# Rotary position products in a transformer layer: a partition shuffle in place of the exchanged projections, in batches 1 to 3

### Which function is being tuned?

```python
x = x + attn(layernorm(x), W_q, W_k, W_v, W_o)
x = x + ffn(layernorm(x), w_gate, w_up, w_down)   # (silu(gate) * up) @ down
# in attn:
Q = X @ W_q.T; K = X @ W_k.T; V = X @ W_v.T       # then split into heads of 8
def _rope(Xh, cos, sin):
    x0 = Xh[..., 0::2]
    x1 = Xh[..., 1::2]
    r0 = cos * x0 - sin * x1
    r1 = sin * x0 + cos * x1
    return jnp.stack((r0, r1), axis=-1).reshape(Xh.shape)
scores = jnp.einsum('bhqd,bhkd->bhqk', _rope(Qh, cos, sin), _rope(Kh, cos, sin)) * DH ** (-0.5)
# causal mask, softmax, times V, then @ W_o.T
```

### What does the change do?

For the q and k of batches 1 to 3 the projections with exchanged weight rows are no longer made. VectorE's `stream_shuffle` reads the plain projection from its PSUM bank once more, exchanges neighbouring partitions and writes the second slice of `rot`; GpSimd multiplies this slice by signed sin in place and then adds the two. The shuffle of q moves from position 4 to 3 in VectorE's program. TensorE's waits ahead of reuses of the two `misc` banks are adapted. Batch 0 keeps both projections.

```diff
@@ -67,11 +50,11 @@
 
 
 PE_AT = {"max_T": 1,
-         "q": 2, "q_swap": 4, "o_T1": 7, "on_T": 9, "w_o": 12,
-         "k": 4, "k_swap": 5, "xn2_T": 8, "gate0": 11, "up0": 13,
+         "q": 2, "o_T1": 7, "on_T": 9, "w_o": 12,
+         "k": 4, "xn2_T": 8, "gate0": 11, "up0": 13,
          "gate1": 4, "up1": 6, "gate2": 8, "up2": 12,
          "down0": 4, "down1": 4, "down2": 6, "down3": 8, "o_T0": 9}
-DVE_AT = {"q": 2, "q_swap": 4, "norm1": 7, "add_x": 13, "spread": 13,
+DVE_AT = {"q": 2, "q_swap": 3, "norm1": 7, "add_x": 13, "spread": 13,
           "means": 1, "k": 4, "centre0": 4, "centre1": 6, "k_swap": 5, "gate0": 12, "up0": 13,
           "gate1": 6, "up1": 7, "gate2": 13, "up2": 13,
           "add_y": 8, "norm0": 13}
@@ -176,6 +159,7 @@
         clear_done, mp, mask_done = sem("clear_done"), sem("mp"), sem("mask_done")
         split = [sem("split_q"), sem("split_k")]
         va_done, rs1_done, rs2_done = sem("va_done"), sem("rs1_done"), sem("rs2_done")
+        sin_done = sem("sin_done")
         MASKS = 5
         CLEARED = 9
         MP, SPLIT = 4, 5
@@ -323,10 +307,12 @@
                                 pe.wait_ge(onat_done, 2 * b - 1)
                             if g == 1 and first:
                                 pe.wait_ge(rot_done, 4 * (b + 1) + 2)
+                                pe.wait_ge(mtc_done, u)
                             if g == 1 and not first:
                                 pe.wait_ge(x2_done, b)
                             if g == 2 and first:
                                 pe.wait_ge(rot_done, 4 * (b + 1) + 4)
+                                pe.wait_ge(mtc_done, u)
                             if g == 3 and first:
                                 pe.wait_ge(vc_done, B - 1)
                             if g >= 2 and not first:
@@ -340,38 +326,26 @@
                         if g == 0 and not last:
                             if p == PE_AT["q"]:
                                 project(b + 1, 0)
-                            if p == PE_AT["q_swap"]:
-                                pe.wait_ge(mtc_done, u + 1)
-                                project(b + 1, 1)
                         if g == 0 and not first:
                             if p == PE_AT["o_T1"]:
                                 if not last:
-                                    pe.wait_ge(rot_done, 4 * (b + 1) + 1)
+                                    pe.wait_ge(rot_done, 4 * (b + 1) + 2)
                                 o_T(b - 1, 1)
                             if p == PE_AT["on_T"]:
                                 on_T(b - 1)
                             if p == PE_AT["w_o"]:
-                                if last:
-                                    pe.wait_ge(mtc_done, u + 1)
-                                else:
-                                    pe.wait_ge(rot_done, 4 * (b + 1) + 2)
+                                pe.wait_ge(mtc_done, u + 1)
                                 w_o(b - 1)
                         if g == 1 and not last:
                             if p == PE_AT["k"]:
                                 project(b + 1, 2)
-                            if p == PE_AT["k_swap"]:
-                                pe.wait_ge(mtc_done, u + 1)
-                                project(b + 1, 3)
                         if g == 1 and not first:
                             if p == PE_AT["xn2_T"]:
                                 if not last:
-                                    pe.wait_ge(rot_done, 4 * (b + 1) + 3)
+                                    pe.wait_ge(rot_done, 4 * (b + 1) + 4)
                                 xn2_T(b - 1)
                             if p == PE_AT["gate0"]:
-                                if last:
-                                    pe.wait_ge(mtc_done, u + 1)
-                                else:
-                                    pe.wait_ge(rot_done, 4 * (b + 1) + 4)
+                                pe.wait_ge(mtc_done, u + 1)
                                 pe.wait_ge(x2tc_done, b)
                                 gate_up(b - 1, 0, 0)
                             if p == PE_AT["up0"]:
@@ -561,9 +535,16 @@
 
             def rotate(b, n):
 
-                dve.wait_ge(proj_done, 4 * b + n + 1)
-                if n % 2 == 0 and not (isinstance(b, int) and b == 0):
+                if isinstance(b, int) and b == 0:
+                    dve.wait_ge(proj_done, n + 1)
+                elif n % 2 == 0:
                     dve.wait_ge(split[n // 2], SPLIT * (b - 1) + 1)
+                    dve.wait_ge(proj_done, 4 + 2 * (b - 1) + n // 2 + 1)
+                else:
+
+                    dve.stream_shuffle(rot[:, n, :], m_b[PROJ_BANK[n - 1]][:, :],
+                                       [p ^ 1 for p in range(32)]).then_inc(rot_done, 1)
+                    return
                 dve.tensor_tensor(rot[:, n, :], m_b[PROJ_BANK[n]][:, :], cos if n % 2 == 0 else sin,
                                   ALU.mult).then_inc(rot_done, 1)
 
@@ -923,6 +904,8 @@
                     wait(rot_done, 4 * b + 2 * w + 2)
                     if not (isinstance(b, int) and b == 0):
                         wait(done, n)
+                    pool.tensor_tensor(rot[:, 2 * w + 1, :], rot[:, 2 * w + 1, :], sin, ALU.mult).then_inc(sin_done, 1)
+                    wait(sin_done, 2 * (b - 1) + w + 1)
                     pool.tensor_tensor(q, rot[:, 2 * w, :], rot[:, 2 * w + 1, :], ALU.add).then_inc(done, 1)
                 if stage == 1:
                     wait(done, n + 2)
```

### What does the profiler show before the change?

One profiled execution on the slowest core, in us unless ns is written; L12 is line 12 of the kernel. 1 busy time (PEld: TensorE's weight loads), 2 busy tenths in 40 slices (PEclk: granted clock), 3 DMA queues, 4 the chain that ended last, 5 costly groups with the idle time before them and its releaser, 6 DMA issues.

```text
span 260.5 us, 4932 instructions
## 1 busy us (share of the span) xinstructions
PE 226.4 (87%) x1582; PEld 111.4 (43%) x1582; DVE 178.7 (69%) x364; ACT 126.0 (48%) x260; POOL 99.3 (38%) x194
## 2 busy tenths in 40 slices
PE   7284779999679999799799999798999999998785
PEld 2132244343315454344255363434463543555365
DVE  2948689987526687968547688768577786832564
ACT  4012715574805565475517382738075645647231
POOL 7717012965400429461402275643113524044110
PEclk9759999999959999999979999999999999999999
DMA  6602583032800070307401343037013400001001
GB/s 205 215 0 45 129 151 42 9 117 87 162 3 2 2 127 2 122 3 192 57 4 40 75 53 123 0 125 123 2 40 73 56 6 1 1 4 40 3 0 40
DMA packets 16650, 16.16 MB, mean 62 GB/s; under 512 B 1752, under 2 KB 15288, under 8 KB 16632
## 3 DMA queue, kind: packets, MB, share of 16 engines
q1 hardware_dynamic: 16632, 15.93, 26.2%
HBM read 8.59 MB, written 6.95 MB: 60 GB/s over the span
## 4 chain that ended last, share of the span: by engine, by line
PE 52%; DMA 15%; DVE 11%; ACT 7%; issue 6%; POOL 6%; SPq 2%; DVEq 0%; ACTq 0%; POOLq 0%
PE o L229 13%; DMA kx<-k_scr 10%; PE nat L202 8%; PE st L215 6%; PE nat L197 6%; PE misc L257 5%; ACT pT L752 4%; DVE xn L533 4%; PE misc L298 3%; PE misc L246 3%; DMA k_scr<-parts 3%; PE misc L290 3%; DVE m_row L511 3%; POOL pT L916 2%; POOL parts L932 1%
## 5 line engine op out<-in xcount | busy, mean ns | idle before, releaser
L511 DVE TENSOR_REDUCE m_row<-nat 128x1 f32<-128x512 f32 (+3 forms) x176 | 109.5, 640 | 41.8 <-PE nat L202 39.8
L752 ACT ACTIVATE pT<-st 128x512 f32<-128x512 f32 x160 | 86.2, 604 | 44.9 <-PE st L215 44.5
L916 POOL TENSOR_SCALAR_AFFINE_SELECT pT<-pT 128x512 f32<-128x512 f32 (+1 forms) x80 | 41.3, 543 | 73.5 <-ACT pT L752 73.4
L202 PE MATMUL nat<-kx,qx 128*128 128x512 bf16 (+3 forms) x256 | 64.5, 304 | 0.0
L215 PE MATMUL st<-qx,kx 128*128 128x512 bf16 (+3 forms) x256 | 56.5, 300 | 2.0 <-ACT pT L752 1.0
L197 PE MATMUL nat<-mask,ident 128*128 128x128 bf16 (+2 forms) x176 | 43.8, 249 | 11.7 <-DMA kx<-k_scr 6.7
L229 PE MATMUL o<-pT,v_aug 128*32 128x256 f32 (+3 forms) x512 | 49.6, 464 | 0.7 <-POOL pT L916 0.7
L197 PEld LDWEIGHTS nat<-mask,ident 128*128 128x128 bf16 x176 | 17.0, 97 | 62.9 <-DVE m_row L511 27.3
L215 PEld LDWEIGHTS st<-qx,kx 128*128 128x128 bf16 x256 | 22.6, 98 | 19.1 <-issue 8.8
L202 PEld LDWEIGHTS nat<-kx,qx 128*128 128x128 bf16 x256 | 23.8, 98 | 8.7 <-issue 1.0
L257 PE MATMUL misc<-xnT,w_proj 128*128 128x512 f32 (+1 forms) x32 | 19.2, 706 | 0.8 <-ACT xnT L756 0.8
(11 more groups left out here) (107 smaller groups left out, 220.5 us busy)
## 6 DMA issues: line engine op xcount, KB each, us to landing
qx<-q_scr SPq DMA_DIRECT2D x7, 384.0 KB
kx<-k_scr SPq DMA_DIRECT2D x7, 384.0 KB
q_scr<-parts SPq DMA_DIRECT2D x3, 384.0 KB, 2.4
k_scr<-parts SPq DMA_DIRECT2D x3, 384.0 KB, 2.6
x_sb<-in_x SPq DMA_DIRECT2D x1, 768.0 KB, 7.2
q_scr<-parts SPq DMA_DIRECT2D x3, 256.0 KB, 2.7
k_scr<-parts SPq DMA_DIRECT2D x3, 256.0 KB, 2.9
out<-x SPq DMA_DIRECT2D x3, 256.0 KB, 2.4
```

The lines of the kernel that those rows point to most:

```text
L202: mm = pe.matmul(o3[:, a, :], qx[:, h, P * j:P * j + P], kx[:, h, 0:w], start=False, stop=True, skip_group_check=True)
L511: dve.reduce_max(m_row[:, g % 2, NB * a0 + j:NB * (a0 + n - 1) + j + 1:NB], nat_b[NAT_SEQ[g * NN + i]][:, 0:n * w].rearrange("p (a k) -> p ...
L752: act.activation(pT[:, g % 2, i, 0:w], st_b[ST_SEQ[g * NS + i]][:, 0:w], ACT.Exp, scale=SCALE).then_inc(exp_done, 1)
L916: pool.affine_select(out=v, in_=v, compare_op=ALU.is_ge, fill=0.0, base=0, pattern=[[0, hi - lo], [1, P]], channel_multiplier=-1).then_inc ...
```

### How long did it take before?

| | |
|---|---|
| median of 3 runs | 263.35 us (261.52 to 264.35) |
| span of the profiled execution | 260.5 us |
| TensorE matmuls (PE) busy | 226.4 us (87%), 1582 instructions |
| VectorE (DVE) busy | 178.7 us (69%) |
| ScalarE (ACT) busy | 126.0 us (48%) |
| GpSimd (POOL) busy | 99.3 us (38%) |
| row maxima, DVE L511 | 109.5 us in 176 |
| projections, PE L257 | 19.2 us in 32 instructions |
| multiplications by cos and sin, DVE L567 | 11.0 us in 16 |
| additions of the two, POOL L926 | 7.6 us in 6 |
| chain that ended last, by engine | PE 52%, DMA 15%, DVE 11%, ACT 7%, POOL 6% |

### What was expected?

TensorE was taken as busiest (87%), coupled to VectorE through row maxima where the change acts. Terms +1.3 +1.3 -0.7 gave about +1.9 us on 263.35 us, with slack 264.8 us; 8 in 10 between 260.5 and 268.0 us.

### What happened to the run time?

The edit cost 1.7% of the run time.

The changed kernel takes 266.43 us (median of 4 runs, 266.07 to 268.2) where the kernel before takes 262.76 us (median of 4, 261.52 to 264.35): 3.7 us more, a ratio of 1.0174 (95% interval 1.0122 to 1.0227). The profiled executions span 264.3 and 260.5 us.

What follows compares the result with a forecast made beforehand.

Steps and rivals of the forecast that it cites:

- +1.3 us for the first batch's k stage: First batch, k stage: GpSimd nearly saturated (11.88 of 14 us), so its added multiplication appears whole, 1.3 us.
- +1.3 us for the k stages of the loop: Two loop batches: second GpSimd operation beside VectorE's centring of xn2, ScalarE's cast waiting too; 0.4 to 0.9 us per batch.
- -0.7 us for the q stages: Group 0, batches 1 to 3's projections: net gain kept from TensorE's dropped products, 0.1 to 0.4 us per batch.
- TensorE's saving turns into waits: Projections of batches 1 to 3: six products, 6.1 us at most; all but 0.7 us returns as waits for row maxima.
- Prices: Per 128x512 operation: VectorE's shuffle costs 0.69 us like the multiplication it replaces; GpSimd's multiplication 1.26 us like its addition.
- The allowance: Ahead of the load of k into kx: some slack, taking about +1.9 us on 263.35 us down to 264.8 us.
- the load of `kx`: End of GpSimd's lengthened chain: this load (6.90 us) stands in the chain of waits and holds up the next batch.

### Why was the prediction right or wrong?

**The outcome.** 264.8 us had been forecast (range 260.5 to 268.0 us), slower by 1.5 us; measured were 266.43 us, slower by 3.7 us (1.7%). The direction and the range held; the size was short by more than half. Of the terms of the sum, +1.3 us for the first batch's k stage came true by luck, +1.3 us for the k stages of the loop was five times too large, and -0.7 us for the q stages became +2.4 us, though TensorE's own part in it was right. That the total stayed in the range owes something to errors of opposite sign.

**Main cause.** GpSimd multiplies 128x512 by sin ahead of its addition (1.27 us each time), and ScalarE's cast of the sum stands in ScalarE's program ahead of exponentials of scores. In group 0 of batch 1 the cast waited 1.34 us instead of 0.51 us; over the kernel its waits for the sum went from 2.5 to 10.2 us. ScalarE executes in order, so exponentials and copies behind the cast came later, score banks stayed occupied and TensorE waited: 3.0 us for exponentials instead of 1.0 us. With the product left out, the six stages that make q and k for batches 1 to 3 took 4.6 us less than in the changed kernel. With the product kept and the casts moved one or two positions later in ScalarE's program, they took 4.2 us less. With the product alone added to the kernel before, it took 267.19 us. The stage lengths are those at full clock. In whole executions the picture is less clear: without the product, three executions took 258.6 to 259.9 us, but seven took 264.1 to 266.7 us, and a trace of the longer kind shows the difference in stretches of lower granted clock. The change's own sum over those stages is +3.9 us at full clock, beside 3.8 us between the two spans; that these agree so well owes something to luck, as outside the stages 3.0 us more at the start and 3.1 us less in groups 2 and 3 cancel.

| six stages, us | length | against before |
|---|---|---|
| kernel before | 75.5 | |
| changed | 79.4 | +3.9 |
| changed, without the product | 74.8 | -0.7 |
| before, with the product added | 81.1 | +5.6 |
| changed, casts later | 75.2 | -0.3 |

(Lengths of groups 0 and 1 of batch 0, plus twice those of batch 1, from one trace of each kernel.)

**TensorE's saving turns into waits.** This step held. The forecast counted six products of 1.02 us, 6.1 us at most, and kept 0.7 us net in the three groups 0, because score blocks wait for row maxima. With no product on GpSimd these groups were 0.05, 0.35 and 0.35 us shorter than before, and groups 1 the same to about 0.1 us. TensorE's matmuls then waited 6.5 us for row maxima instead of 2.8 us, and 1.2 us for exponentials. Beside the product, the rest of the change was worth 1.7 us, 0.79 us of it in each loop group 0, where GpSimd's product could begin 0.78 us earlier.

**The q stages: the step that failed.** For group 0 a gain of 0.1 to 0.4 us per batch was forecast; it lost 1.15 us in batch 0 and 0.62 us in each loop batch, 2.4 us where 0.7 us of gain stood in the sum. The forecast had looked at VectorE and TensorE in this group, and named the cast's wait for group 1 only. The kernel before already had the sign, though not in the length of the wait, which was 0.51 us in batch 1 and nothing in batch 0. GpSimd's sum and ScalarE's cast in group 0 of batch 0, kernel before:

```profile
42.76 1.26 POOL L926 TENSOR_TENSOR rest<-rot 128x512 f32<-128x512 f32 x1 [4.07 <-DVE rot L567]
...
44.09 0.64 ACT L775 ACTIVATE parts<-rest 128x512 bf16<-128x512 f32 x1
```

The sum ended at 44.02 us and the cast began 0.07 us later. So there was no slack, and in the changed kernel the cast waited 0.99 us here, and 0.83 us more than before in batch 1: what was added to GpSimd ahead of the sum, less what the earlier shuffle gave.

**The k stage of the first batch: right in size by luck.** Forecast +1.3 us from a nearly saturated GpSimd; measured +1.24 us (11.39 to 12.63 us). The reason was another. GpSimd, ScalarE and TensorE in this stage of the changed kernel:

```profile
58.75 1.27 POOL L907 TENSOR_TENSOR rot<-rot,const 128x512 f32<-128x512 f32 x1 [1.53 <-DVE rot L545]
...
61.40 0.63 ACT L756 ACTIVATE parts<-rest 128x512 bf16<-128x512 f32 x1 [2.07 <-POOL rest L909]
...
62.56 1.37 PE L199 MATMUL st<-qx,kx 128*128 128x384 bf16 x6 [1.28 <-ACT pT L733]
```

GpSimd was idle for 1.53 us ahead of its product, so it wasn't saturated where it mattered. The cast waited 2.07 us (0.28 us before), and TensorE 1.28 us for an exponential behind the cast, which is the length of the loss. With the casts later in ScalarE's program, the cast still waited 0.88 us and TensorE 1.06 us, and 0.83 us of the loss remained.

**The k stages of the loop: over-sized.** Forecast 0.4 to 0.9 us per batch, from VectorE's centring of xn2 blocked by a second GpSimd operation, with the cast's wait beside it; measured 0.13 us. In the changed kernel, VectorE and then TensorE in group 1 of batch 1:

```profile
112.83 1.39 DVE L507 TENSOR_SCALAR xn<-x,mean_var,rstd 128x128 f32<-128x128 f32 x2
```

```profile
114.36 0.62 PE L230 MATMUL misc<-ident,xn 128*128 128x128 f32 x4 [0.89 <-DVE xn L507]
```

The centring took 1.39 us where it had taken 1.69 us, and TensorE waited 0.89 us where it had waited 1.20 us. Its two operations ended at 114.22 us, beside a product that ran to 113.88 us and a sum that began at 114.02 us; two such operations took 0.59 us earlier in this group, with GpSimd idle. The Trainium skill, SBUF — State Buffer, Who interferes with whom, says that a VectorE instruction in a two-port mode, which `tensor_scalar` can enter, and a GpSimd instruction contend for a shared pair of SBUF ports: whichever issues first has the pair for its whole length, and the other blocks. The lengthened centring agrees; whether it ran in such a mode no run here shows, and the second GpSimd operation didn't lengthen it a second time.

So the small loss is a difference of two terms. From the start of the stage to TensorE's transpose of xn2 it took 7.85 us instead of 8.13 us, 0.28 us less. From there to the end it took 6.74 us instead of 6.33 us, 0.41 us more, since ScalarE's copy of the transposed xn2 stood behind the cast, which waited 2.25 us instead of 0.61 us. With the casts later the second stretch was 6.33 us again, and the stage, 14.18 us, shorter than before the change: that is why the sum for this variant lies under that of the kernel before. The longest wait of the cast thus cost least: much of it passed while TensorE was waiting for the centring anyway.

**Prices.** The shuffle from PSUM took 0.727 us with 0.014 us for loading its mask, against 0.69 us assumed, and the GpSimd product 1.27 us as assumed. The Trainium skill, GPSIMD Engine Reference, Elementwise — side-by-side cycle accounting, gives about 2.6 cycles per element for two inputs, 1.1 us for 512 elements at 1.2 GHz as an estimate; the trace's 1.27 us is a little more.

**The allowance.** The sum was +1.9 us and was taken down to 1.5 us for slack ahead of the load of `kx`. The load did not come later within its group: in group 2 of batch 1 it was issued 5.08 us after the group's start instead of 4.99 us, and TensorE's waits for `kx` were 9.8 us in all against 10.7 us. So the load of `kx`, on which the forecast hung the cost of a longer chain, added no loss of its own, the loss lay in the stages ahead of it, and the allowance went the wrong way.

**The clock.** In the traces compared, stretches of half clock (1.2 instead of 2.4 GHz) lay between 26 and 42 us in the changed kernel, and near 72 to 80 and 128 to 134 us in the kernel before, 3 us either way. That the clock at the start made the difference is excluded: with it held up in both kernels by added matmuls (granted clock 0.98 and 1.00 between 20 and 40 us), they took 263.27 and 257.97 us, 5.3 us apart. What stays open is why a given execution has its half clock where it has it, and so whether the stretch in group 2 of batch 0 of the changed kernel (1.6 us in the pair with added matmuls) belongs to the change, and whether the fewer projections make such stretches more frequent. Open too is the total of the variant with later casts: its stages were under those of the kernel before in the trace of its fastest execution (261.45 us), its median time (264.05 us) was not.

### What carries over to other kernels?

When an operation moves to an engine with spare time, look for the engine that uses its result next and for what stands behind that use in its own program. Compare when the result is ready with when it is used: here 0.07 us lay between them in one stage, and the stage lost 1.15 us to a new operation of 1.27 us although the profile before showed no wait. Then ask whether anyone needs what stands behind: a cast that waited 2.25 us cost 0.41 us where TensorE was held by something else. A busy engine that is relieved gives back only what it doesn't then wait for; here 6.1 us of matmuls gave 0.7 us. Compare stages at the same granted clock, from one marker to the next, before comparing spans; and let consumers of a slower producer move later in an in-order program.

### What did the runs show of the hardware?

The granted clock differs between executions of one program, and between stretches in which TensorE did the same. Without GpSimd's product, the same kernel ran group 1 of batch 1 in 14.52 us at clock 1.00 once and in 16.17 us, with clock 0.79 over 8 us of it, the other time. Ahead of the fall TensorE had been busy 0.77 of 2 us:

```profile
112.00:114.00 2.00, 0.77 (x5) 0.66 (x4) 2.00 (x4) 0.63 (x1) 1.79 (x3) 0.85 0.00 0
114.00:116.00 2.00, 2.00 (x11) 1.31 (x10) 0.74 (x2) 1.10 (x3) 0.52 (x1) 0.50 0.00 0
```

In the other execution the same stretch had the same busy times, and the clock did not fall:

```profile
108.30:110.30 2.00, 0.77 (x8) 0.60 (x7) 2.00 (x4) 0.63 (x1) 1.79 (x3) 1.00 0.00 0
```

Matmuls into idle banks in the waits ahead of the first group, with no other change, made the kernel before 1.8% faster (257.97 against 262.23 us), about as much as the change here cost. In the traces compared, that gain lay in groups 2 and 3 of batches 0 and 1 and not at the start.
